# Four-layer equivariant graph network on one core: a first edge pass that gathers its rows three steps ahead, with VectorE's scatter placement at the end of its step

## The edit

On GpSimd the gathers of steps 0, 1 and 2 are issued before the loop, the third after step 0's rows were spread out. In the loop, step i issues the gather of step i+3 in place of that of step i+2, after a wait for the spread of step i+1. SyncE loads the gather's indices three steps ahead as well. There are still two buffers of rows and two of indices. On VectorE `place` moves behind the two products `vectors_of_node`. No instruction is added or taken away.

```diff
             @block.gpsimd
             def _(pool):
-                for g in (0, 1):
+                for g in range(3):
+                    if g == 2:
+                        pool.wait_ge(spread.sem, spread.at(At.of(0)))
                     for t in range(T):
                         ga.fetch(pool, At.of(g), t)
...
                     if at.within(1, n):
                         sc.add(pool, at.back(1), 0)
                         sc.add(pool, at.back(1), 1)
-                    if at.within(-2, n):
-                        pool.wait_ge(spread.sem, spread.at(at))
+                    if at.within(-3, n):
+                        pool.wait_ge(spread.sem, spread.at(at.next()))
                         for t in range(T):
-                            ga.fetch(pool, at.back(-2), t)
+                            ga.fetch(pool, at.back(-3), t)
                     if at.within(1, n):
                         sc.add(pool, at.back(1), 2)
                         sc.add(pool, at.back(1), 3)
-                walk(pool, n, body, lag=1, ahead=2)
+                walk(pool, n, body, lag=1, ahead=3)
...
-                for g in (0, 1):
+                for g in range(3):
                     ga.index_of(sp, At.of(g))

                 def body(at):
                     copied(at)
                     sc.sp(sp, at)
-                    if at.within(-2, n):
-                        ga.index_of(sp, at.back(-2))
-                walk(sp, n, body, ahead=2)
+                    if at.within(-3, n):
+                        ga.index_of(sp, at.back(-3))
+                walk(sp, n, body, ahead=3)
...
                     for c in range(2):
                         dots(at, c)
-                    sc.place(dve, at)
                     for c in range(2):
                         vectors_of_node(at, c)
+                    sc.place(dve, at)
```

## The computation

```
h   = relu(layernorm(x))
x   = x + _L0_gnn_ref(h, edge_index, edge_attr_32, ...)

# in _L0_gnn_ref: row, col = src, dst; e = edge_attr_32
xs, xv = _split(h[col]);  es, ev = _split(e)
s1 = einsum('ea,eb,abc->ec',   xs, es, W1)      # 0e x 0e -> 0e
s2 = einsum('eai,ebi,abc->ec', xv, ev, W2)      # dot products
v1 = einsum('ea,ebi,abc->eci', xs, ev, W3)
v2 = einsum('eai,eb,abc->eci', xv, es, W4)
tp = concatenate([(s1 + s2) / sqrt(2), ((v1 + v2) / sqrt(2)).reshape(E, -1)])
messages = tp @ Wm + bm
agg = segment_sum(messages, row, num_segments=N)
upd = concatenate([h, agg]) @ Wu + bu
return h + upd
```

## Baseline

| | before |
|---|---|
| median of 3 runs | 7513.35 us (7509.36 to 7519.99) |
| the profiled execution's own time | 7518.59 us |
| its span | 7516.9 us |
| TensorE (PE) busy | 6431.8 us, 86% |
| VectorE (DVE) busy | 5381.5 us, 72% |
| GpSimd (POOL) busy | 3836.9 us, 51% |
| ScalarE (ACT) busy | 3067.2 us, 41% |
| first and last product of the first edge pass (line 889) | 450.3 and 1732.7 us |
| mean granted TensorE clock | 0.909 of full speed |

### Profiler output for the unedited kernel

How to read it: one execution, slowest core, us unless ns; L and a number is a source line. 1 busy time by engine, 2 the same in 40 slices (tenths; PEclk the granted TensorE clock), 3 DMA queues, 4 the chain that set the end, 5 groups by cost and what they waited for, 6 DMA issues and landing times. The chain is left out here.

```text
span 7516.9 us, 123677 instructions
## 1 busy us (share of the span) xinstructions
PE 6431.8 (86%) x33230; PEld 3632.4 (48%) x33230; DVE 5381.5 (72%) x11036; ACT 3067.2 (41%) x7353; POOL 3836.9 (51%) x2846
## 2 busy tenths in 40 slices
PE   8976666665788689878886979999999999999998
PEld 7843333333555588876665953333333333333332
DVE  6665556554666699973334858888888888888886
ACT  6732222224878577755444842222222222222221
POOL 6224444444777333337774015555555555555554
PEclk8888888887999788889888989999999999999999
DMA  8865555553444344444444877878877888788886
GB/s 293 323 212 152 148 149 151 151 150 63 68 70 70 106 157 161 161 131 68 69 67 114 299 250 271 276 277 279 277 272 275 276 280 278 274 278 278 276 280 198
DMA packets 766744, 1490.37 MB, mean 198 GB/s; under 512 B 178764, under 2 KB 295692, under 8 KB 766536
## 3 DMA queue, kind: packets, MB, share of 16 engines
q1 hardware_dynamic: 571016, 1215.09, 46.9%
q0 software_dynamic: 174048, 177.15, 13.3%
q10 hardware_dynamic: 21600, 97.20, 3.4%
HBM read 1182.90 MB, written 306.12 MB: 198 GB/s over the span
## 5 line engine op out<-in xcount | busy, mean ns | idle before, releaser
L1684 POOL TENSOR_TENSOR e_rs<-e_rs,e_a 128x1024 f32<-128x1024 f32 x392 | 927.8, 2367 | 1269.4 <-DVE e_rv L1904 1269.4
L676 POOL DMA_INDIRECT table_X<-e_so,e_si x392 | 724.5, 1848 | 763.8 <-ACT e_so L579 596.9
L1891 DVE TENSOR_TENSOR e_ft<-e_tb,e_a 128x1536 f32<-128x1536 f32 x392 | 688.5, 1756 | 391.3 <-PE e_tb L1977 391.3
L1994 PE MATMUL e_acc<-e_rs,e_w 128*64 128x512 f32 x3136 | 926.7, 603 | 8.3 <-POOL e_rs L1684 8.3
L1994 PE MATMUL e_acc<-e_rv,e_w 128*64 128x512 f32 x2352 | 780.9, 597 | 0.0
L2003 PE MATMUL e_acc<-e_ft,e_w 128*32 128x512 f32 x4704 | 751.5, 598 | 0.0
L1904 DVE TENSOR_TENSOR e_rv<-e_rv,e_a 128x1536 f32<-128x1536 f32 x392 | 687.2, 1753 | 0.8 <-DMA e_rv<-e_spill_v 0.8
L1891 DVE TENSOR_TENSOR e_ft<-e_tb,e_xv 128x1536 f32<-128x1536 f32 x392 | 685.4, 1748 | 0.0
L959 PE MATMUL e_front<-ident,e_xx 128*128 128x128 f32 x784 | 156.5, 352 | 421.8 <-ACT z_dst L824 421.8
L1899 DVE TENSOR_TENSOR e_rs<-e_rs,e_a 128x1024 f32<-128x1024 f32 x392 | 477.4, 1218 | 18.9 <-DMA e_rs<-e_spill_s 18.9
L1491 POOL TENSOR_SCALAR n_zh<-n1b_h,n_zb 128x160 f32<-128x160 f32 x392 | 261.2, 675 | 440.9 <-ACT n1b_h L289 440.9
(11 more groups left out here) (208 smaller groups left out, 15268.3 us busy)
## 6 DMA issues: line engine op xcount, KB each, us to landing
e_rs<-e_spill_s SPq DMA_DIRECT2D x784, 512.0 KB, 5.7
e_rv<-e_spill_v SPq DMA_DIRECT2D x1568, 192.0 KB, 6.0
e_ev<-in_ea SPq DMA_DIRECT2D x196, 384.0 KB, 4.5
e_es<-in_ea SPq DMA_DIRECT2D x98, 512.0 KB
e_xv<-e_spill_v SPq DMA_DIRECT2D x196, 192.0 KB
table_AGG<-n_zero ACTq DMA_DIRECT2D x49, 648.0 KB
n_a<-table_AGG SPq DMA_DIRECT2D x98, 324.0 KB, 4.0
table_HZ<-n_h ACTq DMA_DIRECT2D x49, 644.0 KB
```

The source lines that it names most:

```text
L676: pool.indirect_dma_start(self.core.d[self.table], bass.IndirectOffsetOnAxis(ap=self.index[at.b][:, t:t + 1], axis=0), self.out[at.b][:, t ...
L1684: pool.tensor_tensor(o, o, A0[at.b][:, :].unsqueeze(1).broadcast_to([P, 2, GR]), ALU.mult).then_inc(ss_made.sem, 1)
L1891: dve.tensor_tensor(FT[c % 2][:, 3 * h:3 * h + 3, :], TB[2 * (c % 2) + h][:, :].unsqueeze(1).broadcast_to([P, 3, GR]), x[at.b][:, :, :], A ...
L1994: ins = pe.matmul(AS[S * half:S * (half + 1), :], lhs, rhs, start=j < 2, stop=True, skip_group_check=True)
```

## Measured

Faster: a run takes 4.5% less time than it did.

| | before | with the change |
|---|---|---|
| median | 7516.67 us (7509.36 to 7520.61, 4 runs) | 7174.44 us (7159.31 to 7194.74, 4 runs) |
| ratio | | 0.9547, 95% interval 0.9522 to 0.9573 |
| span of the profiled execution | 7516.9 us | 7175.9 us |

The kernel is 4.5% faster, 342 us; 7162 us was forecast. The first lines of the page after: all engines have the busy time they had, within 50 us, so nearly all of the time came out of waits.

What follows compares the result with a forecast made beforehand. A ring of waits, not an engine, bounds the first edge pass's 27.4 us step; at 19.6 us, 7.8 us saved in about 45 of 49 steps gives 7513 - 351 = 7162 us, 8 in 10 within 7110 to 7235 us.

Steps and rivals of the forecast that it cites:

- the ring: First edge pass: GpSimd's gather, ScalarE's copies and TensorE wait on each other, 27.4 us a step; earlier gather saves 7.8 us.
- The reordering adds and removes no work; I give it nothing.: VectorE's reordering delivers node products some 3 us earlier, which TensorE consumes late anyway; no gain counted.
- GpSimd's sum: GpSimd's step: 13.4 us busy, eight 0.3 us gaps, 2.05 us landing: 17.9 us; all slow 22.0; taken 19.6.
- The landing of the last pair: GpSimd's wait each step for its last two scatter-adds to land, put at 2.05 us, where nothing else runs.
- the adds grow towards 2.96 us: GpSimd's scatter-adds take 2.96 us at a VectorE product, 1.56 us elsewhere; in a shorter step more fall beside one.
- TensorE's floor, 18.5 us: TensorE's part of a step without its wait: 27.4 - 8.9 = 18.5 us; at that step the kernel takes 7113 us.
- The way to the other side: Denser traffic stretches the landing before each first add from 2 to about 12 us; time stays 7530 us; slower 0.02.

## Review

### Why the prediction was right, and which of its steps were not

**The main cause: the gather's landing left the ring.** The prediction said that the step of 27.4 us was a ring of waits: ScalarE's scatter copy, two scatter-adds and four gathers on GpSimd, the landing of these rows, their spreading and turning, and the next scatter copy; gathering a step earlier would open it. That was right and is the whole gain: with the earlier gather alone the kernel took 7094 us (ratio 0.9444 to the kernel before, interval 0.9423 to 0.9464), a gain of 414 us, 8.6 us in each of 48 steps; ScalarE's wait of 12 us a step for the rows is gone from the trace after, and TensorE's of 9 us behind it. The reordering of VectorE's work alone, the scatter placement moved behind the node products, gave a ratio of 1.0046 (1.0027 to 1.0065) and left that wait in place.

**"The reordering adds and removes no work; I give it nothing."** This step failed. It costs: 80 us on top of the earlier gather (7174 against 7094 us, ratios 0.9547 and 0.9444, intervals apart), and 0.46% by itself. The instructions are the same, but GpSimd issues its indirect transfers beside others. In the first edge pass of all eight kernels profiled, an issue that starts while VectorE runs an operation with two operands in SBUF lasts its own time and what was left of that operation's record, less 0.02 to 0.14 us: this holds for each of the 1,519 issues that start 0.03 us or more into such a record. The 34 that start in its first 0.03 us are not held. A scatter-add that starts 0.14 us into a node product took 3.03 us, one that starts ahead of it 1.61; a gather 1.33 to 1.36 us inside such products, 2.50 us where it started 0.14 us into one, and 0.94 to 0.95 outside. Beside the product that reads one operand from PSUM (`e_ve` from `e_t`) the add took 1.54 us, no more than alone. With the placement last, the node products move beside GpSimd's last gather and third add: 0.75 us of issue a step. A further 0.96 us is a longer landing; it fits that the adds now end later against the burst of loads that the gather's landing releases, but no run isolated that. A second order shows the same: with VectorE's copy of the scatter indices moved behind its dot products, another product with both operands in SBUF stands beside the first adds, the adds took 2.42 us on the average and not 1.67, and the kernel took 7249 us. That the cost comes by way of GpSimd was shown: with the gathers split so that GpSimd's ring is covered, the late and the early placement took 7055 and 7043 us, ratios 0.9387 and 0.9382. The Trainium skill, "SBUF — State Buffer", section "SBUF: two separate sides", says that VectorE and GpSimd share a port pair by an exclusive lock, which a VectorE operation with two SBUF inputs takes against a GpSimd one that reads SBUF, and that the one that comes second waits for the other's whole instruction. These traces agree for GpSimd's side, by the lengths just given. For VectorE's they agree in part: beside the issues that came first the node product grew from 1.75 to 1.82 us at most, and the copy that ends the placement took 0.34 us and not 0.17 in 45 of 49 steps after the change, where it starts 0.71 us into an add's issue; it ends 1.05 us into an issue of 1.56 us, so it does not wait for the whole of it. This copy in 600 us of the kernel after, and with the earlier gather alone:

```profile
L654 DVE CAST target_src<-e_own 128x4 f32 x30 | 10.2, 339 | 3.7
```

```profile
L654 DVE CAST target_src<-e_own 128x4 f32 x33 | 5.6, 170 | 4.0
```

**What is left per step, by GpSimd's sum: 19.6 us forecast, 19.8 measured over the pass (20.0 in its middle).** Its form was right and its terms were not, in opposite directions. The landing of the last pair was put at 2.05 us, read where nothing else runs; it was 5.65 us. With the attribute loads cut to 16 of 512 columns it fell to 2.8 us and the kernel to 7044 us, so the load burst makes half of it. Against that I had let the adds grow towards 2.96 us, since more of them would fall beside VectorE's products; they fell to 1.67 us on the average, from 2.08, since both engines are now released by the same landing and the first two adds meet the product with the PSUM operand. By the rows after: 6.7 us of adds, 5.5 of gathers, 2.1 of gaps, 5.65 of landing, 20.0 us. The total of 7162 us against 7174 owes its closeness to luck: these two errors and the missed cost of the reordering cancel. The part that the prediction priced, the earlier gather, measured 7094 us by itself, below its range of 7110 to 7235 us. The Trainium skill, "DMA: Bandwidth & Descriptors", section "Latency and other measured facts", says that the fixed cost of a transfer is mostly the round trip to the memory and grows with its load; the 2.05, 2.8 and 5.65 us here agree in kind, though no run tells the memory's round trip from the queues of the DMA engines.

**TensorE's floor, 18.5 us.** It was read as the step less TensorE's wait, with the records that followed this wait at the lower clock (a granted 0.50 in the first 3.5 us of work). With that idle time gone the granted clock is 0.97 to 0.99 and the same transposes take 1.28 us, not 1.97; kernels that cover GpSimd's landing or shorten it run steps of 17.1 to 17.5 us with TensorE busy 94 to 96%. The floor was 1.0 to 1.4 us too high; the whole change does not reach it.

**The way to the other side.** The prediction named denser traffic that stretches the landing of the adds from 2 to 12 us. Its direction was right, its size was not: 5.65 us on the average, 7.1 at the longest.

### What to carry to other kernels

When a pass's engines are all idle a third of the time, follow one step's releases round until they come back to where they began; a prefetch one step deeper is worth the part of that ring that it takes out, and the next ring is bounded by the issuing engine's own time plus the landing of its last dependent transfer under the full load of the faster pass, not alone. An operation moved on an engine that is not the bottleneck is not free, if another engine's issues wait behind what now stands beside them: change the order separately and time it. Splitting independent issues around a dependent landing (two gathers on either side here) took 119 us for the same instructions.

### What the runs showed of the hardware

- GpSimd's indirect transfers are issued in 0.95 us (gather of 128 rows) and 1.55 us (scatter-add) beside an idle VectorE or one that reads an operand from PSUM (up to 0.09 us more), and in up to 2.58 and 3.17 us when they start inside a VectorE operation with both operands in SBUF; the excess is the rest of that operation's record, not a share of it. So a scatter-add that starts 0.4 us earlier, just ahead of the product, took 1.4 us less.
- It works a little the other way round too: a small VectorE copy that started 0.71 us into a scatter-add's issue took 0.34 us, and 0.17 us elsewhere.
- GpSimd's wait for a pair of scatter-adds to land took 2.05 to 2.62 us at the end of the pass, where its gathers and loads are over, 2.8 us on the average with gathers and tiny loads, and 4.0 to 7.1 us when a burst of ten loads (3.1 MB written) began beside it: 5.65 us on the average with the whole change, 4.69 with the earlier gather alone.
- The order of independent operations on one engine moved the kernel by 1.1%, through another engine.
